# Two graph layers on one core: chain history stored in smaller pieces at its end, and the first messages ahead of a turning

### What is the reference?

```python
h = jnp.maximum(_layernorm(x, axis=-1), 0.0)
# first layer
hp = jax.nn.relu(h @ W_pool.T + b_pool)
m = hp[src] * edge_weight1
neigh = jax.ops.segment_max(m, dst, num_segments=n)
x = x + h @ W_self.T + b_self + (neigh @ W_neigh.T + b_neigh)
# second layer
h = jnp.maximum(_layernorm(x, axis=-1), 0.0)
messages = (h[src] + e) @ msg_W + msg_b
edge_delta = jnp.tanh(_gelu(att_in @ att_W1 + att_b1) @ att_W2 + att_b2)
edge_weight = 1.0 + edge_scale * edge_delta
agg = jax.ops.segment_sum(messages * edge_weight, dst, num_segments=n)
...
```

### Which lines change?

The history of the two tiles before the last (16 chain steps) is stored in pieces of two steps, each as soon as its steps are done, and the wait that frees a history tile counts the pieces. The first group's message products are split: two tiles ahead of the third turning, the rest after it. The third group's gathers are split: two ahead of the first root, two behind it.

```diff
-        def node_rows(eng, i, to):
-            for k in range(GN):
+        def node_rows(eng, i, to, ks=range(GN)):
+            for k in ks:
@@
             def stores(q):
+                if q < NHJ - 3:
+                    return [(q * HJ, (q + 1) * HJ)]
                 if q < NHJ - 1:
-                    return [(q * HJ, (q + 1) * HJ)]
+                    return [(j, j + 2) for j in range(q * HJ, (q + 1) * HJ, 2)]
                 return [(q * HJ, CH - 4), (CH - 4, CH - 2), (CH - 2, CH)]
@@
-                        eng.wait_ge(saved[q % RINGH], 16 * (q // RINGH))
+                        eng.wait_ge(saved[q % RINGH], 16 * sum(len(stores(p)) for p in range(q % RINGH, q, RINGH)))
@@
+                eng.wait_ge(mend_out, 16)
+                node_rows(eng, 2, ngb[0], range(0, 2))
                 root(0)
-                eng.wait_ge(mend_out, 16)
-                node_rows(eng, 2, ngb[0])
+                node_rows(eng, 2, ngb[0], range(2, GN))
@@
-                def messages(i):
+                def messages(i, ks=range(GN)):
                     eng.wait_ge(hT_ready, i + 1)
-                    for k, m in enumerate(tiles_of(i)):
+                    for k, m in [(k, m) for k, m in enumerate(tiles_of(i)) if k in ks]:
@@
                 turn_h(0)
+                messages(0, range(0, 2))
                 turn_n(2)
+                messages(0, range(2, GN))
                 for i in range(NG):
-                    messages(i)
+                    if i > 0:
+                        messages(i)
```

### What does the profiler show before the change?

How to read it: one execution, slowest core, us unless ns; L and a number is a source line. 1 busy time by engine, 2 the same in 40 slices (tenths; PEclk the granted TensorE clock), 3 DMA queues, 4 the chain that set the end, 5 groups by cost and what they waited for, 6 DMA issues and landing times. The chain is left out here.

```text
span 1250.2 us, 19257 instructions
## 1 busy us (share of the span) xinstructions
PE 1034.4 (83%) x5209; PEld 780.9 (62%) x5209; DVE 912.6 (73%) x2694; ACT 639.4 (51%) x1541; POOL 832.4 (67%) x871
## 2 busy tenths in 40 slices
PE   6647978985466740589989999999999999999994
PEld 5424445555335420468767777777777777777783
DVE  6559676676676644357668888888888888888768
ACT  5425444355545544123256556666656666665564
POOL 5677777777777777452376777777777777777112
PEclk9955555555655555689999999999999999999998
DMA  9767767967666667336577777777777777777242
GB/s 253 254 162 283 259 227 236 351 235 253 225 230 232 230 230 239 128 119 189 148 209 210 236 231 233 232 231 233 236 231 240 232 233 231 232 232 233 83 104 84
DMA packets 102763, 270.95 MB, mean 217 GB/s; under 512 B 21353, under 2 KB 42280, under 8 KB 96517
## 3 DMA queue, kind: packets, MB, share of 16 engines
q0 software_dynamic: 53984, 165.07, 43.9%
q1 hardware_dynamic: 46884, 102.91, 24.7%
q10 hardware_dynamic: 1792, 1.75, 0.5%
HBM read 196.59 MB, written 71.92 MB: 215 GB/s over the span
## 5 line engine op out<-in xcount | busy, mean ns | idle before, releaser
L1520 POOL DMA_INDIRECT gbuf<-pm_d,srcs x350 | 336.0, 960 | 119.2 <-issue 102.9
L773 POOL DMA_INDIRECT gath<-hp_d,chain_src x355 | 336.8, 949 | 113.7 <-issue 105.2
L1046 DVE SCALAR_TENSOR_TENSOR hist<-hist,smask,ps 128x256 f32<-128x256 f32 x390 | 186.6, 478 | 151.7 <-ACT ps L817 142.2
L817 ACT ACTIVATE ps<-gath,chain_w 128x256 f32<-128x256 f32 x355 | 152.6, 466 | 234.0 <-DMA gath<-hp_d,chain_src 180.4
L1747 ACT ACTIVATE ps<-ps 128x512 f32<-128x512 f32 x210 | 122.1, 582 | 192.1 <-PE ps L1655 192.1
L1655 PE MATMUL ps<-gbuf,ident 128*128 128x256 f32 x700 | 210.0, 382 | 0.0
L1653 PE MATMUL ps<-qw,halves 128*128 x1254 | 206.1, 273 | 4.0 <-DVE qw L1853 4.0
L1916 DVE TENSOR_TENSOR acc<-ps,acc 112x272 f32 x418 | 181.8, 435 | 11.8 <-PE ps L1677 10.3
L1677 PE MATMUL ps<-gbuf,placed 128*112 128x272 f32 x700 | 174.7, 393 | 1.2 <-ACT placed L1766 1.2
L1653 PEld LDWEIGHTS ps<-qw,halves 128*128 128x128 bf16 x1254 | 123.0, 98 | 73.9 <-issue 5.3
L1937 DVE CUSTOM_DVE_ANT_0 gbuf<-ps,w2b 128x256 f32<-128x256 f32 x350 | 133.6, 418 | 48.7 <-ACT ps L1747 48.6
(11 more groups left out here) (306 smaller groups left out, 1615.3 us busy)
## 6 DMA issues: line engine op xcount, KB each, us to landing
hist_d<-hist SPq DMA_DIRECT2D x48, 1024.0 KB, 4.7
wn<-node_row_d SPq DMA_DIRECT2D x26, 224.0 KB, 3.5
key<-node_row_d SPq DMA_DIRECT2D x26, 224.0 KB
gath<-hp_d,chain_src POOLq DMA_INDIRECT x355, 3.6
gbuf<-pm_d,srcs POOLq DMA_INDIRECT x350, 3.9
xg_d<-xs SPq DMA_DIRECT2D x7, 512.0 KB
xr<-xg_d SPq DMA_DIRECT2D x7, 512.0 KB
hb_d<-gbuf SPq DMA_DIRECT2D x7, 448.0 KB, 3.2
```

The source lines that it names most:

```text
L773: eng.indirect_dma_start(row_at(j), None, hp_d[:, :], bass.IndirectOffsetOnAxis(ap=chain_src[:, j:j + 1], axis=0)).then_inc(got[slot_of(q) ...
L817: eng.activation(weighted_at(j), row_at(j), ACT.Copy, scale=chain_w[:, j:j + 1]).then_inc(gw_ready, 1)
L1046: eng.scalar_tensor_tensor(out=state_at(j), in0=state_at(j - 1) if j else first_state[:, :], scalar=smask[:, j:j + 1], in1=weighted_at(j), ...
L1520: eng.indirect_dma_start(gath3(g % RING)[:, k, 0:2 * D], None, pm_d[:, :], bass.IndirectOffsetOnAxis(ap=srcs[:, g * SG + k:g * SG + k + 1] ...
```

### What were the times without the change?

| | us |
|---|---|
| median of 3 runs | 1250.47 (1249.6 to 1250.8) |
| the profiled execution's own time | 1251.96 |
| its span | 1250.2 |
| TensorE busy | 1034.4 (83%) |
| VectorE busy | 912.6 (73%) |
| GpSimd busy | 832.4 (67%) |
| ScalarE busy | 639.4 (51%) |

### What was predicted before the run?

The prediction took the chain's end to be bound by transfers and TensorE to wait for the third group's gathered rows in the second stretch. Sum: 1250.5 - 3.0 - 1.7 = 1245.8 us, range 1243.6 to 1248.6.

### Did it help?

The edit hardly moved the run time (-0.19%).

The changed kernel takes 1249.06 us (median of 17 executions, 1246.36 to 1250.69), the kernel before, timed beside it, 1250.99 us (17 executions, 1249.6 to 1253.32). The ratio is 0.9981 with a 95% interval of 0.9973 to 0.9988: faster by 0.12 to 0.27%, 1.9 us by the medians. The profiled execution took 1246.36 us, the shortest of the 17, so its span of 1244.6 us shows more of the gain than the median has. The profiled execution of before, 1251.96 us, lay above the median of before. The two traces therefore show which waits changed, but not the usual size of the gain.

A forecast was written before the change was run, and what follows sets the result against it.

The forecast's parts named there:

- The stretch and the mechanism of the stores: Chain's end: last gathered rows wait behind a 1,024 KB store; with two-step stores only the last 256 KB compete.
- The 3.0 us for the landing: Chain's end: rows landing at the median gather are used 3.8 us earlier; with what remains queued, 3.0 us saved.
- At most 0.3 us: First root: two gathers ahead cost it at most 0.3 us, about what it waited anyhow.
- The 1.7 us for the messages ahead of the turning: Node stage: two tiles of messages fill up to 2 us of TensorE's wait for third-group rows; 1.7 us saved.
- What they save should be kept to the end: After both stretches: the long edge loop behind them is untouched, so the savings should last to the kernel's end.

The follow-up runs named there:

- the node part alone: The changed kernel with whole-tile history stores put back, leaving only the messages ahead of the third turning and the split gathers; 1251.25 us against 1251.64 before.
- the root first: Whole change with all four third-group gathers behind the first root: with 13 idle products 0.9953 of the kernel before, with 9 (stores and messages) 0.9964.

### Why was the prediction wrong?

**The main cause of the measured gain.** It is the chain's end. The stores in pieces alone, with the node part undone, took 0.9970 and 0.9987 of the time before in two measurements (3.5 and 1.9 us); the node part alone, with whole stores, took 0.9994, with an interval up to 1.0003. With pieces, most of the 1 MB block is gone when the last row gather is issued, and its rows are used 2.8 to 3.0 us later instead of 7.4 and 6.5. The 1.9 us measured for the whole change are much less than its trace shows (spans of 1250.2 and 1244.6 us), and two further measurements of it gave 5.1 and 3.4 us. The forecast of 4.7 us was 3.0 us for the stores and 1.7 us for the node part. The step that failed most clearly is the 1.7 us: the node part alone took 0.4 us off the median. The other is to take the 3.0 us as steady. The miss itself was narrow (1249.06 us against a range up to 1248.6), and the two further medians, 1246.53 and 1248.01 us, lie inside the range: how much a single measurement shows is in part chance.

**The stretch and the mechanism of the stores: right.** The chain's end was said to wait for rows that compete with a 1 MB store, and two-step stores to let them land near the median gather. In seven of nine traces with pieces the rows were used 2.8 to 3.0 us after their issue, and the steps behind them kept their length (4.74 us from the use of the rows to the first node gather, before and after).

**The 3.0 us for the landing, taken as one steady number: wrong.** That step made the range too narrow. The prediction had only the last 256 KB compete with the last gather. In seven of nine traces with pieces that is so: the stores moved 0.26 MB in the 2.3 us behind the gather's issue, and the pieces save 4.1 us (7.0 us from issue to use on average with whole stores, 2.9 us here). In the other two the last pieces were issued about half a microsecond later against the gather, 0.47 and 0.49 MB were in its way, the rows were used after 5.8 and 6.1 us, and the pieces save about 1 us. The same store code did both. Late rows then meet a second delay, which the prediction did not have: in the trace of before the last row packet lands at 512.55 us, 1.47 us behind the one before it, right behind a 16 KB instruction read that ends at 512.12; so it is in all four traces with late rows (1.34 to 1.47 us). In the seven others the row packets had started by the time of the read, or started within 0.1 us of it. The Trainium skill, "Runtime: NRT & Kernel Launch", section "Instruction fetch mechanics", says that code is fetched in blocks of 16 KiB over a DMA queue of the engine's own and that the cost is mostly hidden. The block size agrees with these traces (16,384 bytes in 0.92 to 1.59 us); in the four traces the cost was not hidden, as the gather's last packet landed behind the read. The Trainium skill, "DMA: Bandwidth & Descriptors", section "Queues, rings and completion order", says that a DMA engine takes its queues in turn, a packet at a time. The traces fit this: the late packet starts within 0.02 us of the end of the read. The records do not name the DMA engine, so that the packet stood behind the read on one engine is inferred.

**"At most 0.3 us" for the gathers ahead of the first root: wrong.** The prediction set the two gathers against the time that GpSimd waited ahead of the root anyhow, 2.48 us in the trace of before. That wait is not steady: in the four traces with stores in pieces and the root ahead of all four gathers it was 1.17, 1.20, 2.77 and 3.59 us. It was long where TensorE ran at the low clock, or where its idle products (results unused, to keep its clock up) pushed the first turning, so that the first addition to x came late. In the four traces with split gathers in which the first group's products ran at the high clock, the root started 0.7 to 1.4 us later (4.09 to 4.79 us behind the addition instead of 3.37). TensorE then idles 2.1 to 2.8 us instead of 1.3, and its turning takes 1.6 to 1.75 us instead of 0.98, at the low clock. In the two other traces with split gathers, both of the whole change, the clock fell sooner, on the first group's products (5.39 us instead of 3.71), which hid the wait and cost as much.

**The 1.7 us for the messages ahead of the turning: mis-sized.** The hole was filled as said. Yet the messages ahead and the split gathers, with whole stores, took only 0.4 us off the median (by the interval, between 1.9 us less and 0.4 us more). The traces show where the rest went. From the first addition to x to the second group's turning, the stretch that this part acts on, it took 21.0 us before, 20.6 and 20.7 with the stores alone, and 18.6, 20.0 and 20.3 in the whole change. With the messages ahead and all four gathers behind the root it took 17.7 us in both traces. In all five traces with messages and split gathers the first messages ran at the low clock (2.1 us for four products), in the two with the root first at the high clock (1.13 us). So with the gathers split most of the messages' gain was lost. In three of the five traces the late root, which left TensorE idle, stands ahead of the low clock; in the other two the root was on time and the clock had already fallen on the first group's products, so there it is not shown that the gathers did it. The medians do not settle it: on one chip the stores with split gathers alone took 1245.83 us, the stores with messages alone 1246.46 us and the stores alone 1249.02 us, but the stores alone gained 1.9 us there and 3.5 us on another chip.

**"What they save should be kept to the end": only in part.** From the second group's turning to the products that prepare the edge loop it took 65.2 us before, and 66.9, 65.2 and 66.9 in the three traces of the whole change. The 1.7 us go into the last group's messages, which run partly at the low clock. They are lost in eight of eleven traces, with whole stores and the node part too (66.9). The unchanged kernel has a single trace, and it lacks them, so whether the change makes them is open.

**What stays open.** The first measurement's 1.9 us, where two later ones of the same kernel gave 5.1 and 3.4, are not explained. Executions with late rows, about 3 us longer, would explain single ones of 1250 us and more, but none of these has a trace, and they are as rare in the first measurement (3 of 17) as in the second (1 of 6). Part of the spread arises ahead of the stretches treated here: the last chain gather was issued anywhere between 504.5 and 507.1 us. Why the last pieces leave half a microsecond later against the gather in some executions, and which engine's code is read, was not tried.

### What carries over to other kernels?

When a stage begins with "all transfers have landed", one late packet sets its time: look at how many bytes stand in the queues when the last transfer is issued, and then at which packet lands last and what it stood behind. Stores issued in pieces, as their data become ready, leave fewer bytes there, at little cost here (the median 2 KB packet took 84 ns, so four take 336 ns, where the median 8 KB packet took 309 ns). Before work is put ahead of a short step on an in-order engine, ask whether the slack it is to fill is there in every execution: here it was 1.2 us in some and 3.6 us in others.

### What did the hardware show that was not expected?

A 16 KB read of code, 47 of which are on the page of before in 1250 us, can stand between the row packets of one gather: in four of eleven traces the last of them started as the read ended and landed 1.34 to 1.47 us behind all others. In these traces it met only rows that were already late behind the stores. And TensorE's clock can take back a saved wait: in five of the seven traces with early rows the first products of the node stage ran at the high clock and took 3.68 us, where the four with late rows took 5.4 to 6.4. In three of these five TensorE then stood idle for 1.2 to 1.5 us, and the next products, on the path, ran partly at 1.2 GHz and took 1.6 to 1.7 us more.
